# Diagonal masks in the self-attention, plasticity tables built in the value stage, plasticity steps without ScalarE and GpSimd

### Which function is being tuned?

```python
qkv = (x @ Wqkv_w + Wqkv_b).reshape(Bb, Ll, 3, Hh, dd)
...
scores = jnp.einsum('bhid,bhjd->bhij', q, k) * scale
causal_mask = jnp.triu(jnp.full((Ll, Ll), -10000.0, dtype=scores.dtype), 1)
attn = jax.nn.softmax(scores + causal_mask, axis=-1)
y_softmax = jnp.einsum('bhij,bhjd->bhid', attn, v)
retention = 1.0 - jax.nn.sigmoid(Lambda_raw)
k_stp = k * scale

def step(state, inp):
    q_t, k_t, v_t = inp
    hebbian = v_t[..., :, None] * k_t[..., None, :]
    state = retention * state + Gamma * hebbian
    y_t = jnp.einsum('bhij,bhj->bhi', W_static + state, q_t)
    return (state, y_t)
...
g = jax.nn.gelu(x @ gate_w1 + gate_b1, approximate=False)
alpha = jax.nn.sigmoid(g @ gate_w2 + gate_b2)
...
y = alpha * y_softmax + (1.0 - alpha) * y_stp
```

### What does the change do?

The scores that lie wholly above the diagonal (queries 0 to 127 with keys 128 to 255) get their mask from one more row of the contraction, row 64 of `K` and `Q`, so the mask multiplications cover only the two diagonal quarters, half as many columns. The buffers are cleared part by part, and each load waits only for its own part; VectorE clears the first part of `K`, and `V` is no longer cleared. The tables of the mix stage are built at the end of the value stage. In the mix stage VectorE adds the bias and multiplies by k in one operation that reads the projection from PSUM; the ScalarE and GpSimd steps and the buffer `vB` are gone.

```diff
@@ -320,7 +320,7 @@
                 over_pairs(dve, B, unit)
 
 
-def value_stage(nc, name, XT, w, bias, dst):
+def value_stage(nc, name, XT, w, bias, dst, mw):
 
     wcols = 2 * P
     with Stage(nc, name) as st:
@@ -358,6 +358,11 @@
                     act.activation(xs[:, u, :, :].rearrange("p s t -> p (s t)"), XT[:, bass.ds(n * L, L)],
                                    ACT.Copy).then_inc(x_copied, 1)
                 over_pairs(act, B, unit)
+                mw.squash_on_act(act)
+
+            @block.gpsimd
+            def _(pool):
+                mw.build_on_pool(pool)
 
             @block.tensor
             def _(pe):
@@ -384,6 +389,7 @@
                                       b_sb[:, :].unsqueeze(1).to_broadcast([P, 2, P]),
                                       ALU.add).then_inc(biased, 1)
                 over_pairs(dve, B, unit)
+                mw.spread_on_dve(dve)
 
 
 def context_stage(nc, name, ctx_in, ident, wk, bk, wv, bv, k_dst, v_dst):
@@ -610,6 +616,7 @@
     K_LOADS = [(0, 3), (0, 2), (0, 1)]
     Q_LOADS = [(0, 3), (1, 2), (2, 1)]
     PAIRS = [(0, 0), (1, 0), (2, 0), (0, 1), (1, 1), (0, 2)]
+    FULL = 64
     MROW = 96
     KR = MROW + 3
     KT = -(-keys // P)
@@ -645,8 +652,8 @@
         rsum = st.sb("rsum", [P, 2, 2, HG])
         yout = st.sb("yout", [P, 2, 2, HG, HD])
         if causal:
-            maskA = st.sb("maskA", [P, 2, L], BF16)
-            maskB = st.sb("maskB", [P, 2, L], BF16)
+            above = st.sb("above", [P, P], BF16)
+            below = st.sb("below", [P, P], BF16)
             scaled = st.sb("scaled", [P, P], BF16)
         if clip:
             raised = st.sb("raised", [P, 2, HG, L])
@@ -729,14 +738,16 @@
         with st.block() as block:
             @block.sync
             def _(sp):
-                sp.wait_ge(zeroed, 3)
                 vd = v_units.rearrange("b (y x) t c -> (b y) x t c", x=groups)
 
                 def load(n, v, b, x):
 
                     kd = k_parts[bass.ds(b, 1)].rearrange("b c (d x g) t -> b c d x g t", d=HD, g=NHD)[:, :, :, x]
                     qd = q_parts[bass.ds(b, 1)].rearrange("b c (d x g) t -> b c d x g t", d=HD, g=NHD)[:, :, :, x]
-                    if not early(n, LOADS):
+                    if early(n, LOADS):
+                        sp.wait_ge(K_zeroed, v + 1)
+                        sp.wait_ge(Q_zeroed, v + 1)
+                    else:
                         sp.wait_ge(b_used, (n - LOADS + 1) * NC)
                         sp.wait_ge(VG_ready, n - LOADS + 1)
                     r = 0
@@ -781,9 +792,10 @@
                         sp.dma_start(y_units[bass.ds(gn, 1), s * P:(s + 1) * P, :].rearrange("a p c -> (a p) c"),
                                      yout[:, p, s, :, :].rearrange("p g d -> p (g d)")).then_inc(y_stored[p], 16)
 
-                for v in range(LOADS - 1):
-                    load_ahead(v, v, 0)
+                load_ahead(0, 0, 0)
+                load_ahead(1, 1, 0)
                 put_maxima(0, 0)
+                load_ahead(2, 2, 0)
 
                 def unit(n, v, j):
                     u = v % 2
@@ -802,25 +814,43 @@
 
             @block.gpsimd
             def _(pool):
-                pool.memset(K[:, :, :, :], 1.0).then_inc(zeroed, 1)
-                pool.memset(Q[:, :, :, :], 0.0).then_inc(zeroed, 1)
-                pool.memset(V[:, :, :, :, :], 0.0).then_inc(zeroed, 1)
+                def clear_queries(v):
+                    pool.memset(Q[:, v, :, :], 0.0).then_inc(Q_zeroed, 1)
+
+                def clear_keys(v):
+                    pool.memset(K[0:MROW, v, :, :], 0.0).then_inc(K_zeroed, 1)
+
+                def set_rows(v):
+                    pool.wait_ge(K_zeroed, v + 1)
+                    pool.memset(K[FULL:FULL + 1, v, :, P:L], BIG_B).then_inc(rows_set, 1)
+                    pool.wait_ge(rows_set, 3 * v + 1)
+                    pool.memset(Q[FULL:FULL + 1, v, :, 0:P], BIG_A).then_inc(rows_set, 1)
+                    pool.wait_ge(rows_set, 3 * v + 2)
+                    pool.memset(K[MROW:KR, v, :, :], 1.0).then_inc(rows_set, 1)
+                    pool.wait_ge(rows_set, 3 * v + 3)
+
+                clear_queries(0)
+                pool.wait_ge(Q_zeroed, 1)
+                pool.memset(scaled[:, :], 0.0).then_inc(masks_ready, 1)
+                pool.memset(above[:, :], 0.0).then_inc(masks_ready, 1)
+                pool.memset(below[:, :], 0.0).then_inc(masks_ready, 1)
+                pool.wait_ge(masks_ready, 3)
+                pool.affine_select(out=scaled[:, :], in_=scaled[:, :], compare_op=ALU.not_equal, fill=BIG_A,
+                                   base=0, pattern=[[-1, P]], channel_multiplier=1).then_inc(masks_ready, 1)
+                pool.affine_select(out=above[:, :], in_=above[:, :], compare_op=ALU.is_ge, fill=BIG_B,
+                                   base=0, pattern=[[-1, P]], channel_multiplier=1).then_inc(masks_ready, 1)
+                pool.affine_select(out=below[:, :], in_=below[:, :], compare_op=ALU.is_ge, fill=BIG_B,
+                                   base=0, pattern=[[1, P]], channel_multiplier=-1).then_inc(masks_ready, 1)
                 pool.memset(VG[:, :, :, :, :, :], 0.0).then_inc(ones_set, 1)
                 pool.wait_ge(ones_set, 1)
                 pool.memset(VG[:, :, :, :, :, HD:HD + 1], 1.0).then_inc(ones_set, 1)
-                if causal:
-                    pool.memset(maskA[:, :, :], 0.0).then_inc(masks_ready, 1)
-                    pool.memset(maskB[:, :, :], 0.0).then_inc(masks_ready, 1)
-                    pool.memset(scaled[:, :], 0.0).then_inc(masks_ready, 1)
-                    pool.wait_ge(masks_ready, 3)
-                    pool.affine_select(out=scaled[:, :], in_=scaled[:, :], compare_op=ALU.not_equal, fill=BIG_A,
-                                       base=0, pattern=[[-1, P]], channel_multiplier=1).then_inc(masks_ready, 1)
-                    for s in range(2):
-
-                        pool.affine_select(out=maskA[:, s, :], in_=maskA[:, s, :], compare_op=ALU.is_ge, fill=BIG_B,
-                                           base=s * P, pattern=[[-1, L]], channel_multiplier=1).then_inc(masks_ready, 1)
-                        pool.affine_select(out=maskB[:, s, :], in_=maskB[:, s, :], compare_op=ALU.is_ge, fill=BIG_B,
-                                           base=-s * P, pattern=[[1, L]], channel_multiplier=-1).then_inc(masks_ready, 1)
+                pool.wait_ge(ones_set, 2)
+                set_rows(0)
+                for v in range(1, LOADS):
+                    clear_queries(v)
+                    pool.wait_ge(Q_zeroed, v + 1)
+                    clear_keys(v)
+                    set_rows(v)
                 if clip:
                     pool.memset(pick[:, :], 1.0).then_inc(masks_ready, 1)
                     pool.wait_ge(masks_ready, 1)
@@ -835,13 +865,16 @@
                     h, tiles, a, b, k = piece_of(i)
                     w = b - a
                     if i == 0:
+                        if early(n, LOADS):
+                            pe.wait_ge(rows_set, 3 * n + 3)
                         pe.wait_ge(K_loaded[v], loads * 16 * K_DMAS)
                     if clip and i == 0 and not early(n, 1):
                         pe.wait_ge(low_ready, n)
                     elif not (early(n, 1) and i < 2):
                         pe.wait_ge(a_reduced, n * NA + (i - 1))
                     if causal:
-                        pe.matmul(sa[:, i % 2, :], scaled[:, :], maskA[:, :, :].rearrange("p s t -> p (s t)"),
+                        quarters = sa[:, i % 2, :].rearrange("p (q t) -> p q t", t=P)
+                        pe.matmul(quarters[:, 0:4:3, :], scaled[:, :], above[:, :].unsqueeze(1).to_broadcast([P, 2, P]),
                                   start=True, stop=False, skip_group_check=True)
                     for x, s in enumerate(tiles):
                         ins = pe.matmul(sa[:, i % 2, x * w:(x + 1) * w], Q[0:MROW, v, h, s * P:(s + 1) * P],
@@ -865,8 +898,8 @@
                         pe.wait_ge(b_exp, n * NC + (c - 1))
                     if causal:
                         for x in range(2):
-                            pe.matmul(sb_[:, c0(u, c), 2 * x:2 * x + 2, :], scaled[:, :],
-                                      maskB[:, t, :].unsqueeze(1).to_broadcast([P, 2, L]),
+                            pe.matmul(sb_[:, c0(u, c), 2 * x:2 * x + 2, t * P:(t + 1) * P], scaled[:, :],
+                                      below[:, :].unsqueeze(1).to_broadcast([P, 2, P]),
                                       start=True, stop=False, skip_group_check=True)
                     for x in range(HG):
                         ins = pe.matmul(sb_[0:r, c0(u, c), x, :], K[:, v, g * HG + x, t * P:t * P + r],
@@ -903,9 +936,7 @@
                         pe.matmul(sa[:, x, :], pick[:, :], Q[:, v, 2 * x:2 * x + 2, :].rearrange("r g t -> r (g t)"),
                                   start=True, stop=True).then_inc(low_spread, 1)
 
-                pe.wait_ge(zeroed, 3)
```

(170 more changed lines are left out.)

### What did one profiled run look like?

The page is one execution under the profiler, slowest core; times in us unless marked ns, Lnnn a source line. Parts: engine busy times, 40 slices in busy tenths (PEclk is TensorE's granted clock), DMA queues, the critical chain, the costliest instruction groups (busy, mean ns, idle before and its releaser), DMA issues. The chain is left out here.

```text
span 6518.0 us, 129937 instructions
## 1 busy us (share of the span) xinstructions
PE 5340.4 (82%) x45929; PEld 2778.1 (43%) x45975; DVE 4697.5 (72%) x8463; ACT 3029.6 (46%) x4548; POOL 2056.1 (32%) x2623
## 2 busy tenths in 40 slices
PE   3588856888888849968597999998766999999669
PEld 2243343222222234424356888886434333333234
DVE  6466966999999945457656777774565999999654
ACT  0233323777777722223433444444323777777522
POOL 0201535777777730004026555550025000000000
PEclk6799977999999969989796888887977999999879
DMA  2221045222222210002344333433137222222100
GB/s 67 45 47 22 9 138 185 59 62 58 58 62 59 52 53 1 0 9 103 118 142 119 113 113 116 117 114 103 52 91 230 60 65 67 65 65 67 56 12 13
DMA packets 740085, 486.52 MB, mean 75 GB/s; under 512 B 512088, under 2 KB 673472, under 8 KB 733952
## 3 DMA queue, kind: packets, MB, share of 16 engines
q1 hardware_dynamic: 739584, 479.45, 25.9%
HBM read 281.75 MB, written 196.37 MB: 73 GB/s over the span
## 5 line engine op out<-in xcount | busy, mean ns | idle before, releaser
L1507 ACT ACTIVATE c0a_raised<-c0a_sb 128x1024 f32<-128x1024 f32 (+1 forms) x832 | 836.3, 1025 | 318.2 <-PE c0a_sb L1318 313.9
L1271 POOL TENSOR_SCALAR c0a_prob<-c0a_raised 128x1024 f32<-128x1024 f32 (+1 forms) x832 | 864.7, 1039 | 365.1 <-ACT c0a_raised L1507 333.6
L1507 ACT ACTIVATE c1a_prob<-c1a_sb 128x1024 f32<-128x1024 f32 (+1 forms) x832 | 828.4, 1029 | 201.1 <-PE c1a_sb L1318 197.3
L1395 DVE TENSOR_REDUCE c1a_pmax<-c1a_sa 128x2 f32<-128x802 f32 (+1 forms) x704 | 697.9, 991 | 64.6 <-PE c1a_sa L1286 62.1
L1395 DVE TENSOR_REDUCE c0a_pmax<-c0a_sa 128x2 f32<-128x802 f32 (+1 forms) x704 | 696.8, 990 | 55.5 <-PE c0a_sa L1286 52.3
L1286 PE MATMUL c0a_sa<-c0a_K,c0a_Q 48*128 48x401 bf16 (+1 forms) x2048 | 471.5, 350 | 182.2 <-DVE c0a_pmax L1395 105.7
L1286 PE MATMUL c1a_sa<-c1a_K,c1a_Q 48*128 48x401 bf16 (+1 forms) x2048 | 465.0, 345 | 103.8 <-DVE c1a_pmax L1395 44.5
L1337 PE MATMUL c0a_pv<-c0a_prob,c0a_V 128*9 128x256 f32 x6656 | 525.9, 387 | 4.7 <-POOL c0a_prob L1271 4.1
L1337 PE MATMUL c1a_pv<-c1a_prob,c1a_V 128*9 128x256 f32 x6656 | 517.9, 382 | 0.9 <-issue 0.5
L1286 PEld LDWEIGHTS c0a_sa<-c0a_K,c0a_Q 48*128 48x128 bf16 x2048 | 128.8, 93 | 669.9 <-DVE c0a_pmax L1395 356.8
L3110 PE MATMUL dd_lb<-dd_src 64*128 64x128 f32 (+1 forms) x3584 | 356.2, 345 | 39.0 <-DVE dd_AB L3301 15.7
(11 more groups left out here) (609 smaller groups left out, 10726.6 us busy)
## 6 DMA issues: line engine op xcount, KB each, us to landing
dd_src<-unit_in SPq DMA_DIRECT2D x32, 1024.0 KB, 7.9
k_ctx<-c0k_parts SPq DMA_DIRECT2D x16, 1200.8 KB, 5.7
c0a_K<-k_ctx SPq DMA_DIRECT2D x128, 150.1 KB
k_ctx<-c1k_parts SPq DMA_DIRECT2D x16, 1200.8 KB, 6.0
c1a_K<-k_ctx SPq DMA_DIRECT2D x128, 150.1 KB
unit_in<-ds_raw SPq DMA_DIRECT2D x32, 512.0 KB, 2.6
unit_v<-ds_vs SPq DMA_DIRECT2D x32, 512.0 KB, 2.6
unit_in<-dp_res SPq DMA_DIRECT2D x32, 512.0 KB, 3.0
```

Of the source, the lines that this page charges most:

```text
L1271: pool.tensor_scalar(prob[0:r, in_ring(v, c), :, :, :], raised[0:r, in_ring(v, c), :, :, :], 1.0, math.exp(-FLOOR), ALU.min, ALU.max).then ...
L1395: dve.tensor_reduce(pmax[:, u, :, 2 * pr + s, k], sa2[:, :, 0:w], AX.X, ALU.max).then_inc(a_reduced, 1)
L1507: act.activation(dst[0:r, in_ring(v, c), :, :, :], sb_[0:r, in_both(v, c), :, :, :], ACT.Exp).then_inc(b_exp, 1)
```

### How long did it take before?

| | |
|---|---|
| time before, median of 3 | 6515.49 us (6505.9 to 6515.85) |
| profiled execution, its own time | 6520.41 us |
| span of its profile | 6518.0 us |
| busy, share of the span | PE 82%, DVE 72%, ACT 46%, POOL 32% |
| mean granted TensorE clock | 0.887 of full speed |
| value stage, first copy of x to end of the last bias add | 136.3 to 163.9 us |
| attention, first buffer clear to first score | 167.4 to 211.5 us |
| mix stage, first scan to last residual add | 636.0 to 825.8 us |

### Did it help?

| | before | after |
|---|---|---|
| time, median of 4 runs each, same chip | 6510.69 us (6504.6 to 6515.85) | 6433.1 us (6428.08 to 6439.79) |
| span of the profile | 6518.0 us | 6438.1 us |
| mean granted TensorE clock | 0.887 | 0.887 |
| first copy of x in the value stage to first clear of the attention | 31.1 us | 34.4 us |
| first clear to first score | 44.1 us | 16.3 us |

The account below looks back on a forecast made before the run. TensorE was taken to limit the attention, and VectorE to carry the mix steps with TensorE nearly as loaded. Barrier-separated savings of 21 + 36 + 10 + 15 = 82 us gave 6434 us, range 6403 to 6470.

Parts of the forecast that it names:

- start of the attention, less the longer value stage: Start of the attention: first load freed after about 3.5 us, minus 25 us; value stage 4 us longer; 21 us net.
- masks over half the columns: Attention, TensorE the limit: two mask groups lose half their columns, 55 us of issue, 36 us counted after waits.
- tables out of the mix stage: Mix stage: without its tables the first scan starts 10 us earlier.
- steps on VectorE alone: Mix stage: VectorE carries scan, read and product, about 2.35 us a step; 175 us against 189.7, minus 15 us.
- The strongest case against: Mix stage: PSUM product over 1.5 us undoes its gain; attention only trades work for waits; 6530 us, slower 0.02.

### Why was the prediction right?

The kernel went from 6510.69 to 6433.1 us, ratio 0.9874 (0.9858 to 0.989). The prediction was 6434 us, as a sum of four terms in stretches with barriers between them. The main cause is that three stretches of the first block became shorter at once, and the largest part is less TensorE work in the self-attention: putting the full masks back, alone, made its loop 37.1 us longer, to the 395.7 us of before. The terms, as predicted and as the two traces show them:

| term | predicted | measured | shown by |
|---|---|---|---|
| start of the attention, less the longer value stage | 21 us | 24.5 us | clearing all of Q and K before the first load: 23.2 us longer to the first score |
| masks over half the columns | 36 us | 37.1 us | full masks back: 37.1 us longer |
| tables out of the mix stage | 10 us | 9.8 us | the two traces alone; no run puts the tables back by themselves |
| steps on VectorE alone | 15 us | 15.2 us | old steps back: 19.0 us longer |
| sum | 82 us | 86.6 us | start of the next stage, 828.6 to 742.0 us |

Start of the attention. The prediction said that a quarter of a 13.75 us clear frees the first load after 3.5 us, and that load to score keeps its 15.8 us. The first held (3.6 us); the second was the part of the sum that was too small, since only one load was issued before the score, which then came 12.7 us behind it. With all clears ahead of the loads, which are then issued back to back, it was again 15.3 us. The tables lengthened the value stage by 3.3 us, predicted 4. So the term came out 3.5 us larger. The split has a price in the loop that the prediction did not have. GpSimd's later clears run beside the first unit, and the three VectorE casts of its maxima took 1.78, 3.22 and 1.51 us instead of 0.21. TensorE's waits for the DMA of the maxima were 23.0 us, and 20.3 us with the clears whole; the loop was then 2.1 us shorter, which by itself is within its variation.

The masks. The prediction took 55 us of TensorE issue (512 multiplications, 0.11 us each, which is rather 56) and gave 19 of it to new waits, for VectorE's maxima and the maxima's DMA. The total is right, 37.1 us; the way there is only partly so. The new wait that the runs show best is one that the prediction had not named, for VectorE's copy of the output out of PSUM: 17.3 us with full masks, 23.1 us without. The wait for the maxima grew too, by 8.5 us in the rows, but by less in truth, since mask records are missing from the trace it is compared with. The wait for the DMA did not grow by the masks: it is 23.0 us with the full masks back and without. In all, TensorE's idle time in the loop grew from 55.7 to 63.6 us and its busy time fell by 45, not by 55 us. The larger part of that difference is the clock, for which the prediction had no term. In the changed kernel the granted clock was 0.50 (1.2 GHz) until 28 us after the first score, and TensorE did about 23 us of the loop's work at that level; with the full masks back the clock rose to 2.4 GHz 4 us after the first score, fell back for 14 us around TensorE's wait for the first maxima, and about 9 us of work were done at the lower level. Half the difference of these two figures, 7 us, is my estimate of what the clock takes back. So the 36 us came near because the sum of the losses was right, though not the losses named; that part is luck.

The loop itself varies: with the same attention code it took 358.6, 360.3, 361.2 and 363.6 us in four traces, so by these traces the masks are worth 32 to 37 us. A later expectation, that the scores which VectorE reduces would give only 12 of the 37 us, was wrong: with their mask alone full the loop took 378.5 us. The busy shares explain the outcome: TensorE 87% in the loop before, VectorE 60%. Freed time on the limiting engine came through to about two thirds, and neither half of the work was hidden behind VectorE.

The tables. 16 small VectorE operations, a 2.3 us copy and an activation stood ahead of the first scan. They cost 9.8 us there and 3.3 us in the value stage, where part of them runs while the last stores land. In the kernel before, the first six of those small operations began 1.0 to 1.2 us apart, beside GpSimd's products; the other ten, with GpSimd idle, began 0.14 us apart, as all sixteen do in the changed kernel. So moving them also made them cheaper.

The steps. The prediction said that GpSimd's product slowed VectorE's reads to 1143 ns, and that taking it over would be paid by what this costs. That mechanism holds. The means of scan and read fell from 1556 and 1143 to 1217 and 669 ns, which is 21.7 + 30.3 = 52 us over 64 steps; the new product takes 0.66 us of VectorE's issue, 42 us; the 4.3 us wait for GpSimd went too: 52 - 42 + 4 = 14 us, measured 15.2. That it is a collision and no handoff was shown by spare GpSimd work that nothing waits for: with a multiplication of two SBUF buffers beside each step the read took 1653 ns and the stretch 63.8 us longer; with a memset of about the same length the read took 665 ns and the stretch was no longer. By the Trainium skill, "SBUF — State Buffer", section "Who interferes with whom", a VectorE instruction with two SBUF inputs contends with a GpSimd instruction that reads SBUF and not with one that only writes, and one with at most one SBUF input, outside certain modes, does not contend. Both runs agree: the read and the scan have two SBUF inputs; the product, which takes one input from PSUM, stayed at 738 ns beside the reads.

The strongest case against, that the product from PSUM takes over 1.5 us, did not come: 746 ns.

What stays open. The touched stretches gave 86.6 us and the spans differ by 79.9 us, the medians by 77.6 us. The code behind them is the same, and from the start of the next stage to the end it took 5689.4 us before and 5696.1 us after. In the six experiments, where that code is the same again, it took 5686.7 to 5702.4 us. So the missing 7 to 9 us lie within what these stages vary by from one execution to another. Whether a small part of them belongs to the change was not tested. The 82 us of the sum were 4.6 us short in the touched part. They were also taken from a time before of 6515.49 us, which as a median of four is 6510.69. The variation of the unchanged stages hid both in the total: a total within 1 us of the prediction is luck. The four terms came within 4 us each, the one for the masks with some luck of its own.

### What carries over to other kernels?

Where stages are parted by barriers, price a change stage by stage and check each term on start times; the difference of the totals also holds the variation of everything unchanged, here more than 10 us, and one trace of one stretch can be off as well, here by 5 us. Before leaving elementwise work on GpSimd, look at what its reads do to VectorE: if VectorE's two-input operations are longer than the same shape elsewhere in the trace, taking the work over can cost less than it frees, most of all when one input comes straight from PSUM. When work is taken off TensorE, look at its granted clock at the start of the stage before and after: less work can mean a later rise. Clear or set only what the first load needs ahead of it, and make that the first thing in the queue; look at what the later clears then run beside.

### What did the runs show of the hardware?

- The collision goes by order of issue. A scan begun 0.22 us before GpSimd's product kept 1.21 us and the product took 2.04 us, where the shortest of the kernel before took 1.26; the read issued behind it took 1.68 instead of 0.67 us. In the kernel before, a scan begun 0.18 us behind a product took 2.28 us.
- The granted clock at the start of the attention loop differed with the masks. In the first 20 us behind the first score it was 0.76 in the three traces whose first scores have masks of 512 columns (the kernel before and two runs), and 0.50 in the five with 256. In the kernel before TensorE was busy in all of the 3 us ahead of the rise; in the changed one in 11.9 of its first 20 us.
- The time of a GpSimd memset hangs on the elements per partition and not on the number of partitions. These three clear 96, 3 and 1 partitions (groups of the changed kernel, 90 to 780 us); the row sets of one and three partitions cost 7.1 us for each of the four buffers.

```profile
L829 POOL MEMSET s_K<- 3x4096 bf16 x4 | 14.0, 3506 | 0.2
...
L821 POOL MEMSET s_K<- 96x4096 bf16 x3 | 10.5, 3512 | 0.2
...
L825 POOL MEMSET s_K<- 1x2048 bf16 x4 | 7.2, 1797 | 0.2
```

- VectorE cleared as much as one of those clears (96 x 4096 bf16, written as 2048 words of 4 bytes) in a row of 1.76 us, half of GpSimd's 3.51 us.
- GpSimd's writes can collide as well, with another kind of operation. In the changed kernel these casts of one SBUF input ended as the GpSimd clears beside them ended; without one the same cast takes 0.21 us. The operation with two SBUF inputs between them kept its 0.28 us beside the clear. With the clears whole, two of the three casts took 0.21 us and one, beside a row set, 3.01.

```profile
201.04 1.78 DVE L1010 CAST s_mparts<-s_mfull 32x128 bf16<-32x128 f32 x1
202.80 3.51 POOL L821 MEMSET s_K<- 96x4096 bf16 x1
...
202.85 0.28 DVE L1012 TENSOR_TENSOR s_mrest<-s_mfull,s_mparts 32x128 f32<-32x128 f32 x1
203.17 3.22 DVE L1014 CAST s_mparts<-s_mrest 32x128 bf16<-32x128 f32 x1
206.37 1.80 POOL L825 MEMSET s_K<- 1x2048 bf16 x1
```

- Likewise, in the kernel before the copy into `m_wve` took 1.60 us beside a GpSimd memset; in the changed one, with GpSimd idle, 0.68 us. No run tested this by itself.
